# One exponential activation for a sequence in place of two, in an audio-tower block on one core

## The chip, the core and the metric

The kernel runs on one core of a Trainium2 chip. A core has five engines that run side by side, each with its own in-order queue: TensorE (PE, with its weight loads PEld), VectorE (DVE), ScalarE (ACT), GpSimd (POOL) and SyncE (SP), which here only issues DMAs. They are held together by semaphores. The metric is the device time of one execution in microseconds (us); the lower the better.

## What is computed

The input x has 64 sequences of 375 rows of 256 features. Cut to what matters:

```python
y = swapaxes(x, 1, 2)
for _ in range(2):
    y = wavelet_low_pass(y, h0)          # 8 taps, stride 2: 375 rows -> 191 -> 99 rows
h = swapaxes(y, 1, 2)                    # (64, 99, 256)

n = layernorm(h)
q, k, v = rope(n @ Wq.T), rope(n @ Wk.T), n @ Wv.T         # 16 heads of 16
att = softmax(q k^T / 4) per head
h = h + (att @ v) @ Wu.T + bu

n = layernorm(h)
a = relu(s0 * concat(n, -n) @ (+-1 matrix k0)) * 2         # 1024
a = relu(s1 * a @ (+-1 matrix k1)) * 2                     # 1024
out = h + s2 * a @ (+-1 matrix k2)                         # 256
```

After the wavelet a sequence has T = 99 rows. The softmax is over 99 keys, for 16 heads of 64 sequences.

## The kernel before

**Groups.** The 64 sequences are worked on in 16 groups of four (`GB = 4`). While group g goes through its attention, the feed-forward layers of group g - 1 (`layer0`, `layer1`, `layer2_T`) and the wavelet and projections of group g + 1 are done in between. Group 0 has no feed-forward work yet; group 1 is written out in `second()`, groups 2 to 13 run in a hardware loop over `steady()`, group 14 is `steady()` once more, group 15 is `last()`, and a last pass does the feed-forward layers of group 15. The order of the work is written out by hand for each engine; an engine takes its instructions in exactly this order, and a wait holds up all that stands behind it.

**Precision.** Most fp32 products are made from two fp16 parts (a high and a low one): ScalarE writes the high part out of PSUM (`high0`, `high1`, `o_round`, `high_part`, `y1T_copy`, `y2_high`), VectorE subtracts it to get the low one (`low`, `o_lower`, `low_part`, `y1_lower`, `y2_low`).

**Attention of one sequence n.** The scores of its 16 heads lie in `pA`, four PSUM banks of 4 x 99 columns each.
1. `scores` (L538): TensorE writes the scores, keys as columns. It needs the high parts of k (`k_high`) and of q laid out by DMA (`qMh_laid`).
2. `top` (L1821) on VectorE takes the maximum of each row; `max_turn` (L544) turns it; `spread_top` (L1828) spreads it.
3. `scores_T` (L558, L561): TensorE writes the transposed scores minus the maximum into `pA` and signals `st_done`.
4. `exp` (L1312): ScalarE writes `ET = exp(back * pA)` to SBUF. It is called twice, r = 0 for banks 0 and 1 and r = 1 for banks 2 and 3, 99 partitions x 792 columns each, and each call adds 1 to `exp_done`.
5. `attend` (L586): 32 small fp32 matmuls into `pO`, in four quarters q = 0, 2, 1, 3 of eight. Quarters 0 and 2 read the first half of `ET`, quarters 1 and 3 the second.
6. `cut_o` (L1838) and `norm_o` on VectorE transpose and divide; `o_round` (L1319, ScalarE) and `o_lower` (L1711, L1715, VectorE) make the parts; `project` (L595) multiplies by Wu into `pM`. Then `residual`, `stats2`, the power on GpSimd, `center2`, `norm2`, `y2_turn`, `y2_high`, `y2_low` prepare the feed-forward input.

**What comes in ahead for the next group.** `dwt` (L440) is the wavelet of a sequence; `h_copy` (L1203, ScalarE) takes it to SBUF; `stats1` (L1720), the power on GpSimd (L2299) and `center1` (L1730, which writes `nb1`) lead to `norm1` (L1209, ScalarE, writes `y1` and `y1_done`); `y1_turn` (L446) transposes it. `y1_turn` of a later sequence also waits for `o_cut`, since it writes over `pO`. `y1T_copy` (L1225) and `y1_lower` (L1698) make its parts; `values` (L432) makes v. At the end of a group the projections `qk` (L432), `rope` on VectorE (L1800, L1804) and GpSimd (L2337, L2341), and `high_part` (L1305 for q, L1300 for k) prepare the next group's q and k; SP's `lay_high` lays out q with eight DMAs (L323).

**What stands between the two halves on ScalarE.** In the first sequence of groups 1 to 14 it is one `h_copy`. In the second nothing. In the third it is one `high1`. In the fourth of groups 1 to 14 it is `high_part(g + 1, 2)`, `high_part(g + 1, 3)` and a `v_copy`. In group 0 nothing stands there in the first and the last sequence, and `o_round` of the sequence before in sequences 1 and 2. In group 15 only the third sequence has a `high1` there.

**TensorE's order around it in `steady()`** (L927 to L945): `scores_T(g, 0)`, `dwt`, four small pieces of `layer1`, `attend(g, 0)`, `scores(g, 1)`, two pieces, `y1_turn`, `z_turn`, two pieces, `max_turn`, one piece, `values`, `scores_T(g, 1)`. In `first_period` of group 0 it is `scores_T`, `values`, `project` of the sequence before, `dwt`, a few matmuls that keep the clock up, `attend`, `scores`.

Of the kernel before, what the change touches and what calls it, by code (L numbers as in the profile page):

```python
# [21 lines left out]
ACT = mybir.ActivationFunctionType  # L22
# [5 lines left out]
T = (T1 + TAPS - 1) // 2  # L28
# [67 lines left out]
def build(nc, x, h0, Wq, Wk, Wv, Wu, bu, k0, k1, k2, s0, s1, s2, rope_cos, rope_sin, out):  # L96
    with ExitStack() as ctx:
# [281 lines left out]
        def _(pe):  # L379
# [142 lines left out]
            def scores(g, s):  # L522
# [3 lines left out]
                if s == 0:  # L526
                    if not isinstance(g, int) or g:
                        pe.wait_ge(exp_done, 2 * n)
                    pe.wait_ge(k_high, DC * (g + 1))
                    pe.wait_ge(qMh_laid, 16 * HC * (g + 1))  # L530
                else:
                    pe.wait_ge(exp_done, 2 * n)
                cols = slice(s * T, s * T + T)
# [31 lines left out]
            def attend(g, s, front, ahead, again):  # L565
# [15 lines left out]
                for q in (0, 2, 1, 3):  # L581
                    if q < 2:
                        pe.wait_ge(exp_done, 2 * n + q + 1)
                    for j in range(QH):
                        at = (PAIR * (q // 2) + j % PAIR) * T
                        mm = pe.matmul(pO[32 * j:32 * j + 32, BQ * SQ * q:BQ * SQ * q + T], V[0:T, s, q * QH + j, :],  # L586
                                       ET[0:T, PAIR * (q % 2) + j // PAIR, at:at + T], start=True, stop=True)
# [590 lines left out]
        def _(act):  # L1178
# [127 lines left out]

            def exp(n, r, again):
                act.wait_ge(st_done, n + 1)
                if again and r == 0:
                    act.wait_ge(av_done, n)  # L1310
                half = slice(PAIR * r, PAIR * r + PAIR)
                nc.scalar.activation(ET[0:T, half, :], pA[0:T, half, 0:BW], ACT.Exp,  # L1312
                                     scale=back[0:T, 0:1]).then_inc(exp_done, 1)
# [32 lines left out]
            def group(g, attn, front, ahead, ffn):  # L1346
# [28 lines left out]
                def first_period(s):  # L1375
# [4 lines left out]
                    signed_weight(s + 3)  # L1380
                    exp(s, 0, s > 0)
                    if s:
                        o_round(s - 1, s > 1)
                    exp(s, 1, s > 0)
                    if s:
# [10 lines left out]
                def period(s, heads):  # L1396
# [10 lines left out]
                    if s and rows:  # L1407
                        v_copy(n - 1 + GB, s - 1, True, pO)
                    exp(n, 0, s or ffn)
                    exp(n, 1, s or ffn)  # L1410
                    if rows and s < GB - 2:
# [21 lines left out]
                def first_heads(n):  # L1433
                    v_copy(n - 1 + GB, GB - 2, True, pO)
                    h_copy(n + GB + 1, 0, 2, True)
                    o_round(n - 1, True)
                    exp(n, 0, True)
                    exp(n, 1, True)
                    high_part(1, 2, True)
# [20 lines left out]
            def steady(g, ahead):  # L1460
# [20 lines left out]
                y1T_copy(n + GB + 1, 1, g + 1)  # L1481
                exp(n, 0, True)
                h_copy(n + GB + 2, 2, g + 1, True)
                exp(n, 1, True)
                norm1(n + GB + 2, 2)
# [5 lines left out]
                h_copy(n + GB + 3, 3, g + 1, True)  # L1491
                exp(n + 1, 0, True)
                exp(n + 1, 1, True)
                high1(f, 3, True)
# [5 lines left out]
                v_copy(n + GB + 1, 1, True, pO)  # L1500
                exp(n + 2, 0, True)
                high1(f, 4, True)
                exp(n + 2, 1, True)
                high1(f, 5, True)
# [3 lines left out]
                y2_high(n + 1, 1, g, True)  # L1508
                exp(n + 3, 0, True)
                high_part(g + 1, 2, True)  # L1510
                high_part(g + 1, 3, True)
                v_copy(n + GB + 2, 2, True, pO)
                exp(n + 3, 1, True)
                norm2(n + 2, 2, True)
# [7 lines left out]
            def second():  # L1522
                g, n, f, ahead = 1, GB, 0, True
                high1(f, 0, False)
                y1T_copy(n + GB + 1, 1, g + 1)
                exp(n, 0, True)
                h_copy(n + GB + 2, 2, g + 1, True)
                exp(n, 1, True)
                norm1(n + GB + 2, 2)
# [5 lines left out]
                h_copy(n + GB + 3, 3, g + 1, True)  # L1535
                exp(n + 1, 0, True)
                exp(n + 1, 1, True)
                high1(f, 3, False)
# [5 lines left out]
                v_copy(n + GB + 1, 1, True, pO)  # L1544
                exp(n + 2, 0, True)
                high1(f, 4, False)
                exp(n + 2, 1, True)
                high1(f, 5, False)
# [3 lines left out]
                y2_high(n + 1, 1, g, True)  # L1552
                exp(n + 3, 0, True)
                high_part(g + 1, 2, True)
                high_part(g + 1, 3, True)
                v_copy(n + GB + 2, 2, True, pO)
                exp(n + 3, 1, True)
                norm2(n + 2, 2, True)
# [7 lines left out]
            def last():  # L1566
# [15 lines left out]
                high1(f, 0, True)  # L1582
                exp(n, 0, True)
                exp(n, 1, True)
                high1(f, 1, True)
                high1(f, 2, True)
                o_round(n, True)
                exp(n + 1, 0, True)
                exp(n + 1, 1, True)
                high1(f, 3, True)  # L1590
                norm2(n, 0, True)
                y2_high(n, 0, g, True)
                o_round(n + 1, True)
                exp(n + 2, 0, True)
                high1(f, 4, True)
                exp(n + 2, 1, True)
                high1(f, 5, True)
# [3 lines left out]
                y2_high(n + 1, 1, g, True)  # L1601
                exp(n + 3, 0, True)
                exp(n + 3, 1, True)
                norm2(n + 2, 2, True)
# [833 lines left out]
```

## Time and profile before

| | us |
|---|---|
| median of 3 runs | 1023.27 |
| lowest and highest | 1021.44, 1024.72 |
| the profiled execution | 1021.31 |
| its span, first to last instruction | 1019.2 |
| TensorE busy | 948.6 (93%) |
| VectorE busy | 760.9 (75%) |
| ScalarE busy | 463.9 (46%) |
| GpSimd busy | 251.7 (25%) |
| mean granted clock of TensorE, of full speed | 0.987 |

The times in the timelines are us from the start of the span. A row of a timeline has start, length, engine, line, operation, output <- inputs, shapes, a count if several are merged, and in brackets the idle time of the engine before it with what released it. No bracket means that the engine went on without a pause. An instruction can start before the one ahead has ended: lengths overlap at the seams. Group 6 is the stretch from about 404 to 463 us; groups 2 to 13 look alike and are 58.97 us apart.

### The profile page before, as it was taken

The numbers are of one execution on the slowest core, as the hardware profiler recorded it, in microseconds if no ns is written. First come the engines' busy times: TensorE is split into PE (matmuls) and PEld (weight loads), VectorE is DVE, ScalarE is ACT, GpSimd is POOL, SyncE is SP. The second block draws the span as 40 slices with busy tenths as digits, with TensorE's granted clock in tenths as the row PEclk, the third lists the DMA queues.
The fourth block names the chain that finished last, engine by engine and source line by source line (L and its number), as shares of the span: only waits on it lengthen the run. The fifth ranks groups of instructions, "written<-read, shape, count | busy, mean of one in ns | idle before, by whom it ended". The sixth has DMA issues, their size and how long they took to land.

```text
span 1019.2 us, 29450 instructions
## 1 busy us (share of the span) xinstructions
PE 948.6 (93%) x10530; PEld 602.5 (59%) x10530; DVE 760.9 (75%) x1814; ACT 463.9 (46%) x941; POOL 251.7 (25%) x345
## 2 busy tenths in 40 slices
PE   5666999999999999999999999999999999999988
PEld 3443655656566665656566565656656566665556
DVE  6677687877878787777878777777778877786751
ACT  2543445454454445445454545445454544544431
POOL 3423131230414123141402214140221404031000
PEclk9797999999999999999999999999999999999999
DMA  8321301212122121312212131221213121101001
GB/s 228 100 74 37 88 8 50 86 40 77 53 59 57 46 84 39 88 42 61 69 32 84 39 97 35 64 71 31 81 39 97 35 79 38 41 18 30 18 9 41
DMA packets 73227, 60.20 MB, mean 59 GB/s; under 512 B 13600, under 2 KB 73184, under 8 KB 73184
## 3 DMA queue, kind: packets, MB, share of 16 engines
q1 hardware_dynamic: 70784, 58.14, 20.2%
q10 hardware_dynamic: 2400, 1.49, 0.6%
q8 instruction: 27, 0.44, 0.2%
q14 instruction: 16, 0.13, 0.0%
HBM read 33.63 MB, written 6.49 MB: 39 GB/s over the span
## 4 chain that ended last, share of the span: by engine, by line
issue 60%; PE 19%; POOL 14%; DVE 5%; ACT 1%; POOLq 1%; DMA 0%; ACTq 0%; DVEq 0%
PE pF L638 8%; POOL turned L2337 5%; POOL h_bias L2310 3%; POOL roped L2341 2%; POOL rs L2304 2%; POOL rs L2299 2%; PE pF L622 1%; PE pM L595 1%; PE pO L432 1%; PE pA L558 1%; PE pO L586 1%; PE pF L651 1%; PE pO L622 1%; PE pF L675 1%; PE pF L432 1%
## 5 line engine op out<-in xcount | busy, mean ns | idle before, releaser
L638 PE MATMUL pF<-a0h,w 128*128 128x396 f16 x1024 | 339.5, 332 | 4.9 <-DVE turned L1804 4.6
L638 PE MATMUL pF<-a0l,w 128*128 128x396 f16 x1024 | 337.2, 329 | 0.0
L638 PEld LDWEIGHTS pF<-a0h,w 128*128 128x128 f16 x1024 | 99.1, 97 | 83.2 <-issue 14.0
L2304 POOL TENSOR_TENSOR rs<-ve,half 99x1 f32<-99x1 f32 x64 | 35.0, 547 | 411.7 <-DVE ve L1868 411.7
L1312 ACT ACTIVATE ET<-pA,back 99x792 f32<-99x792 f32 x128 | 116.1, 923 | 44.5 <-PE pA L561 44.3
L638 PEld LDWEIGHTS pF<-a0l,w 128*128 128x128 f16 x1024 | 99.8, 97 | 54.6
L1344 ACT ACTIVATE a1h<-pF 128x396 f16<-128x396 f32 x128 | 64.0, 500 | 134.7 <-PE pF L638 134.7
L1821 DVE TENSOR_REDUCE mx<-pA 99x16 f32<-99x1584 f32 x64 | 113.6, 1774 | 0.4 <-PE pA L538 0.4
L2299 POOL TENSOR_TENSOR rs<-ve,half 128x1 f32<-128x1 f32 x64 | 35.4, 554 | 234.7 <-DVE ve L1724 234.7
L1884 DVE SCALAR_TENSOR_TENSOR a1l<-pF,a1h 128x396 f16<-128x396 f32 x128 | 70.1, 557 | 18.5 <-ACT a1h L1344 18.5
L2337 POOL TENSOR_TENSOR turned<-turned,sinT 128x396 f32<-128x396 f32 x64 | 61.5, 961 | 73.9 <-DVE turned L1804 73.9
L651 PE MATMUL pF<-a1h,w 128*128 128x396 f16 x240 | 79.5, 331 | 0.0
L1859 DVE SCALAR_TENSOR_TENSOR h<-pM,back,h_bias 99x256 f32<-99x256 f32 x64 | 30.7, 480 | 64.8 <-PE pM L595 64.8
L651 PE MATMUL pF<-a1l,w 128*128 128x396 f16 x240 | 79.1, 329 | 0.0
L595 PE MATMUL pM<-wuh,oS 128*99 128x256 f16 x256 | 60.9, 278 | 16.0 <-DVE oS L1715 16.0
L2341 POOL TENSOR_TENSOR roped<-roped,turned 128x396 f32<-128x396 f32 x64 | 68.8, 1075 | 5.0
L1209 ACT ACTIVATE y<-h_blk,nb,rs 128x256 f32<-128x256 f32 x64 | 38.4, 600 | 61.0 <-DVE nb L1730 61.0
L1319 ACT CAST oP<-o 128x256 f16<-128x256 f32 x64 | 25.8, 403 | 84.2 <-DVE o L1848 84.2
L595 PE MATMUL pM<-wul,oS 128*99 128x256 f16 x256 | 60.1, 275 | 0.0
L586 PE MATMUL pO<-ET,V 99*32 99x99 f32 x2048 | 58.1, 253 | 0.2 <-ACT ET L1312 0.2
L586 PEld LDWEIGHTS pO<-ET,V 99*32 99x32 f32 x2048 | 43.2, 110 | 21.4 <-issue 16.4
L1698 DVE TENSOR_TENSOR y1l<-pO,y1h 128x200 f16<-128x200 f32 x60 | 21.8, 364 | 37.8 <-ACT y1h L1225 37.3
(204 smaller groups left out, 2049.5 us busy)
## 6 DMA issues: line engine op xcount, KB each, us to landing
X<-in_x_dram SPq DMA_DIRECT2D x128, 128.0 KB, 2.2
X<-in_x_dram SPq DMA_DIRECT2D x64, 112.0 KB, 2.1
h_prev<-h SPq DMA_DIRECT2D x64, 99.0 KB
out_dram<-ob SPq DMA_DIRECT2D x64, 99.0 KB
X<-in_x_dram SPq DMA_DIRECT2D x64, 96.0 KB, 2.1
h_tok<-h_blk SPq DMA_DIRECT2D x192, 25.0 KB
qMl<-ql SPq DMA_DIRECT2D x128, 24.8 KB, 1.9
qMh<-qh SPq DMA_DIRECT2D x124, 24.8 KB, 1.9
```

Source lines behind the costliest of these rows:

```text
L586: mm = pe.matmul(pO[32 * j:32 * j + 32, BQ * SQ * q:BQ * SQ * q + T], V[0:T, s, q * QH + j, :], ET[0:T, PAIR * (q % 2) + j // PAIR, at:at ...
L595: mm = pe.matmul(pM[0:T, 0:D], oS[:, q, 0:T], part[:, q, :], start=(q == 0 and part is wuh), stop=(q == NQ - 1 and part is wul))
L638: mm = pe.matmul(pF[m % 2][:, 0:N], w1[:, c, m * 128:(m + 1) * 128], part[:, c, :], start=(c == 0 and part is a0h), stop=(c == C1 - 1 and ...
L651: mm = pe.matmul(pF[r][:, 0:N], w2[:, c, r * 128:(r + 1) * 128], part[:, c, :], start=(c == 0 and part is a1h), stop=(c == C2 - 1 and part ...
L1312: nc.scalar.activation(ET[0:T, half, :], pA[0:T, half, 0:BW], ACT.Exp, scale=back[0:T, 0:1]).then_inc(exp_done, 1)
L1344: nc.scalar.activation(a1h[:, m, :], pF[m % 2][:, 0:N], ACT.Relu).then_inc(hi1, 1)
L1821: nc.vector.tensor_reduce(mx[0:T, :].rearrange("p (j i) -> p j i", j=RT)[:, :, 0:BH], pA[0:T, :, 0:BW].rearrange("p j (i t) -> p j i t", i ...
L1884: nc.vector.scalar_tensor_tensor(al[:, m, :], p[:, 0:N], 0.0, ah[:, m, :], ALU.max, ALU.subtract).then_inc(lo, 1)
L2299: nc.gpsimd.tensor_tensor(rs1[:, :], ve1[:, :], half[:, :], ALU.pow).then_inc(rstd1, 1)
L2304: nc.gpsimd.tensor_tensor(rs2[0:T, :], ve2[0:T, :], half[0:T, :], ALU.pow).then_inc(rstd2, 1)
L2337: nc.gpsimd.tensor_tensor(tv, tv, sinT[:, i % 2, :].unsqueeze(1).to_broadcast([128, GB, T]), ALU.mult).then_inc(sin_done, 1)
L2341: nc.gpsimd.tensor_tensor(roped[:, i, :], roped[:, i, :], turned[:, i, :], ALU.add).then_inc(rk_done if i < 2 else rq_done, 1)
```

## The change

`exp` loses its half index: one activation reads all four banks (99 x 1584) and adds 1 to `exp_done`. In each place where ScalarE's order has the two calls, one call stands in the place of the first, and what stood between them follows it. TensorE's waits count one for each sequence: `scores` waits for n in place of 2n, `attend` waits once, ahead of quarter 0, in place of once ahead of quarter 0 and once ahead of quarter 1. What is computed stays the same. The parts for `second()` and `last()` repeat those of `steady()` and are left out here:

```diff
@@ scores
-                        pe.wait_ge(exp_done, 2 * n)
+                        pe.wait_ge(exp_done, n)
...
@@ attend
                 for q in (0, 2, 1, 3):
-                    if q < 2:
-                        pe.wait_ge(exp_done, 2 * n + q + 1)
+                    if q == 0:
+                        pe.wait_ge(exp_done, n + 1)
...
-            def exp(n, r, again):
+            def exp(n, again):
                 act.wait_ge(st_done, n + 1)
-                if again and r == 0:
+                if again:
                     act.wait_ge(av_done, n)
-                half = slice(PAIR * r, PAIR * r + PAIR)
-                nc.scalar.activation(ET[0:T, half, :], pA[0:T, half, 0:BW], ACT.Exp,
+                nc.scalar.activation(ET[0:T, :, :], pA[0:T, :, 0:BW], ACT.Exp,
                                      scale=back[0:T, 0:1]).then_inc(exp_done, 1)
...
@@ first_period
-                    exp(s, 0, s > 0)
+                    exp(s, s > 0)
                     if s:
                         o_round(s - 1, s > 1)
-                    exp(s, 1, s > 0)
...
@@ steady
-                exp(n, 0, True)
+                exp(n, True)
                 h_copy(n + GB + 2, 2, g + 1, True)
-                exp(n, 1, True)
                 norm1(n + GB + 2, 2)
...
-                exp(n + 1, 0, True)
-                exp(n + 1, 1, True)
+                exp(n + 1, True)
...
-                exp(n + 2, 0, True)
+                exp(n + 2, True)
                 high1(f, 4, True)
-                exp(n + 2, 1, True)
                 high1(f, 5, True)
...
-                exp(n + 3, 0, True)
+                exp(n + 3, True)
                 high_part(g + 1, 2, True)
                 high_part(g + 1, 3, True)
                 v_copy(n + GB + 2, 2, True, pO)
-                exp(n + 3, 1, True)
                 norm2(n + 2, 2, True)
```

## Rows read from the trace of the kernel before

**Rows 1.** The page, parts 1 and 4: busy time by engine; the chain by engine.

```profile
PE 948.6 (93%) x10530; PEld 602.5 (59%) x10530; DVE 760.9 (75%) x1814; ACT 463.9 (46%) x941; POOL 251.7 (25%) x345
...
issue 60%; PE 19%; POOL 14%; DVE 5%; ACT 1%; POOLq 1%; DMA 0%; ACTq 0%; DVEq 0%
```

**Rows 2.** Costliest groups (page, part 5); timeline of ScalarE, last sequence: start, length.

```profile
L1312 ACT ACTIVATE ET<-pA,back 99x792 f32<-99x792 f32 x128 | 116.1, 923 | 44.5 <-PE pA L561 44.3
...
966.45 1.73 ACT L1312 ACTIVATE ET<-pA,back 99x792 f32<-99x792 f32 x2 [0.50 <-PE pA L561]
```

**Rows 3.** Groups of ScalarE's instructions: count | busy us, mean ns | idle, releaser.

```profile
L1209 ACT ACTIVATE y<-h_blk,nb,rs 128x256 f32<-128x256 f32 x64 | 38.4, 600 | 61.0 <-DVE nb L1730 61.0
...
L1251 ACT ACTIVATE w<-k_raw,sgn 128x1024 f16<-128x1024 uint8 x6 | 7.3, 1237 | 2.5 <-DVE sgn L1651 2.5
```

**Rows 4.** Timeline of ScalarE, group 6, first sequence: start, length, line [idle before].

```profile
408.50 0.92 ACT L1312 ACTIVATE ET<-pA,back 99x792 f32<-99x792 f32 x1 [0.71 <-PE pA L561]
409.32 0.36 ACT L1203 COPY h_blk<-pO 128x256 f32<-128x256 f32 x1
409.57 0.93 ACT L1312 ACTIVATE ET<-pA,back 99x792 f32<-99x792 f32 x1
411.60 0.60 ACT L1209 ACTIVATE y<-h_blk,nb,rs 128x256 f32<-128x256 f32 x1 [1.10 <-DVE nb L1730]
```

**Rows 5.** Timeline of TensorE, group 6, the same stretch.

```profile
410.39 0.89 PE L586 MATMUL pO<-ET,V 99*32 99x99 f32 x32
...
412.89 0.38 PE L446 MATMUL pO<-ident,y 128*128 128x128 f32 x2
...
415.64 0.27 PE L432 MATMUL pO<-wTh,y1h 128*99 128x256 f16 x1
...
416.39 0.29 PE L558 MATMUL pA<-qMh,kh 32*99 32x198 f16 x4
```

**Rows 6.** Timeline of VectorE, group 6, the same stretch.

```profile
411.48 0.70 DVE L1838 STREAM_TRANSPOSE oB<-pO 128x512 f32<-128x512 f32 x1
...
414.63 0.36 DVE L1698 TENSOR_TENSOR y1l<-pO,y1h 128x200 f16<-128x200 f32 x1
415.17 0.57 DVE L1828 TENSOR_TENSOR mB<-pA,row_mask 128x396 bf16<-128x396 f32 x1 [0.18 <-PE pA L544]
```

**Rows 7.** Timelines of ScalarE and TensorE, group 6, fourth sequence and group 7's start.

```profile
441.89 0.53 ACT L1305 ACTIVATE qh<-roped 128x396 f16<-128x396 f32 x1 [0.38 <-POOL roped L2341]
...
449.28 0.40 PE L538 MATMUL pA<-kh,qMh 32*99 32x99 f16 x16 [0.40 <-ACT kh L1300]
...
450.87 0.28 PE L595 MATMUL pM<-wuh,oS 128*99 128x256 f16 x1 [0.42 <-DVE oS L1715]
```

**Rows 8.** Timelines of ScalarE and TensorE, group 0, sequences 1 and 2.

```profile
59.05 0.39 ACT L1319 CAST oP<-o 128x256 f16<-128x256 f32 x1
...
60.70 0.31 PE L595 MATMUL pM<-wuh,oS 128*99 128x256 f16 x1 [1.73 <-DVE oS L1715]
...
72.00 0.28 PE L595 MATMUL pM<-wuh,oS 128*99 128x256 f16 x1 [1.83 <-DVE oS L1715]
```

**Rows 9.** Timelines of VectorE and TensorE, group 1.

```profile
118.93 0.36 DVE L1698 TENSOR_TENSOR y1l<-pO,y1h 128x200 f16<-128x200 f32 x1
...
119.44 0.27 PE L432 MATMUL pO<-wTh,y1h 128*99 128x256 f16 x1
```

**Rows 10.** Timelines of ScalarE, TensorE and its weight loads, last group.

```profile
938.16 1.73 ACT L1312 ACTIVATE ET<-pA,back 99x792 f32<-99x792 f32 x2 [1.01 <-PE pA L561]
...
939.48 1.01 PE L586 MATMUL pO<-ET,V 99*32 99x99 f32 x32
...
968.24 0.33 PEld L586 LDWEIGHTS pO<-ET,V 99*32 99x32 f32 x16 [0.39 <-ACT ET L1312]
```

**Rows 11.** Busy time by engine in stretches of group 0; PEclk is TensorE's granted clock.

```profile
70.28:73.70 3.42, 1.70 (x24) 1.61 (x28) 1.71 (x4) 1.46 (x4) 0.00 (x0) 1.00 0.43 124
...
83.94:87.35 3.41, 3.41 (x12) 1.46 (x10) 2.55 (x8) 1.21 (x3) 3.29 (x5) 0.50 0.02 5
```

More of the change, by code:

```diff
@@ L531, in scores @@
                 else:
-                    pe.wait_ge(exp_done, 2 * n)
+                    pe.wait_ge(exp_done, n)
                 cols = slice(s * T, s * T + T)
@@ L1408, in period @@
                         v_copy(n - 1 + GB, s - 1, True, pO)
-                    exp(n, 0, s or ffn)
-                    exp(n, 1, s or ffn)
+                    exp(n, s or ffn)
                     if rows and s < GB - 2:
@@ L1481, in steady @@
                 y1T_copy(n + GB + 1, 1, g + 1)
-                exp(n, 0, True)
+                exp(n, True)
                 h_copy(n + GB + 2, 2, g + 1, True)
-                exp(n, 1, True)
                 norm1(n + GB + 2, 2)
@@ L1525, in second @@
                 y1T_copy(n + GB + 1, 1, g + 1)
-                exp(n, 0, True)
+                exp(n, True)
                 h_copy(n + GB + 2, 2, g + 1, True)
-                exp(n, 1, True)
                 norm1(n + GB + 2, 2)
@@ L1535, in second @@
                 h_copy(n + GB + 3, 3, g + 1, True)
-                exp(n + 1, 0, True)
-                exp(n + 1, 1, True)
+                exp(n + 1, True)
                 high1(f, 3, False)
@@ L1544, in second @@
                 v_copy(n + GB + 1, 1, True, pO)
-                exp(n + 2, 0, True)
+                exp(n + 2, True)
                 high1(f, 4, False)
-                exp(n + 2, 1, True)
                 high1(f, 5, False)
@@ L1552, in second @@
                 y2_high(n + 1, 1, g, True)
-                exp(n + 3, 0, True)
+                exp(n + 3, True)
                 high_part(g + 1, 2, True)
@@ L1556, in second @@
                 v_copy(n + GB + 2, 2, True, pO)
-                exp(n + 3, 1, True)
                 norm2(n + 2, 2, True)
@@ L1582, in last @@
                 high1(f, 0, True)
-                exp(n, 0, True)
-                exp(n, 1, True)
+                exp(n, True)
                 high1(f, 1, True)
@@ L1587, in last @@
                 o_round(n, True)
-                exp(n + 1, 0, True)
-                exp(n + 1, 1, True)
+                exp(n + 1, True)
                 high1(f, 3, True)
@@ L1593, in last @@
                 o_round(n + 1, True)
-                exp(n + 2, 0, True)
+                exp(n + 2, True)
                 high1(f, 4, True)
-                exp(n + 2, 1, True)
                 high1(f, 5, True)
@@ L1601, in last @@
                 y2_high(n + 1, 1, g, True)
-                exp(n + 3, 0, True)
-                exp(n + 3, 1, True)
+                exp(n + 3, True)
                 norm2(n + 2, 2, True)
```

## The prediction

> **What bounds the kernel now.** I read the engine totals first: TensorE is busy 948.6 of 1019.2 us and ScalarE 463.9 [rows 1]. Then the chain that ended last: 60% of it is "issue", time in which the engine waited for nothing, and 19% is PE; ACT has 1% [rows 1]. The kernel is bound by TensorE's queue, which runs in order. ScalarE's own time is worth nothing; what counts is when one of its results comes later than TensorE's turn for it. The reader should see in the timelines which instructions of TensorE have an idle time and a releaser beside them (they are late already) and which start without one (they have slack, and how much can be read off).
>
> **What the change saves on ScalarE.** There are 128 exponentials of 99x792 in the trace, 923 ns each, in 64 pairs [rows 2]. Two back to back end 1.73 us after the first began [rows 2], so about 0.11 us of the second is hidden already. The trace has no exponential over 1584 columns. The nearest rows for a slope are the two Identity activations with a pointer scale and a pointer bias: 256 columns took 600 ns and 1024 took 1237 ns [rows 3], 637/768 = 0.83 ns a column. Estimate: 0.922 + 792 x 0.00083 = 1.58 us for the long one, and 1.58 - 0.10 = 1.48 us until the next instruction starts, where the half lets the next start after 0.82 us (408.50 to 409.32, [rows 4]). Bounds: no fixed cost saved, 2 x 0.82 = 1.64 us until the next starts and 1.73 in length; or 0.1 us less than I take, 1.38. I take 1.48, since those rows are of the same engine and kind. A pair thus costs 0.15 us less of ScalarE, 64 x 0.15 = 9.6 us, all off the path.
>
> The Trainium skill ("ScalarE: Activation LUTs", Rules for kernel authors) budgets some 0.3 us for each ACTIVATE plus 0.83 ns an element; alone, that would give back about 64 x 0.3 = 19 us of ScalarE's time. The same page (section What ACT_TABLE_LOAD costs) says that neighbours overlap by about 93 ns, which speaks against a part of this gain. This trace agrees: 1.73 us for two of 0.92. By the page the long one is 0.186 + 0.093 + 1.32 = 1.60 us, an estimate that would leave the sum below as it is.
>
> **What moves.** In about half of the sequences something stood between the halves; it now waits 1.48 instead of 0.82 us after the exponentials' start: 0.66 us later (bounds 0.56 and 0.82). The second half's place is free, but what stood behind it was waiting for something else: after 409.57 the next one has 1.10 us of idle for VectorE [rows 4]. No DMA is moved except through what follows.
>
> *First sequence of a group, 14 groups (1 to 14), the rows repeat in each.* The copy h_copy at 409.32 moves to 409.98. VectorE's statistics, GpSimd's power and VectorE's nb follow it directly (norm1 at 411.60 waited 1.10 us for nb), so norm1 goes from 411.60-412.20 to 412.26-412.86 [rows 4], and VectorE's transpose cut_o, in order behind nb, from 411.48-412.18 to 412.14-412.84 [rows 6]. y1_turn of TensorE waits for both and starts at 412.89 with no idle before it [rows 5]. A released TensorE starts 0.06 us after the releaser's end (966.45 + 1.73 = 968.18 [rows 2], and 968.24 [rows 10]): 412.92 for norm1, 412.90 for cut_o. Delay 0.03 us; some TensorE waits look a little longer, so I take 0.07 and keep 0 and 0.19 + 0.04 (step 0.82: 413.08 against 412.89, and y1_lower below) as bounds. On VectorE the 0.66 us goes on: y1_lower from 414.63-414.99 to 415.29-415.65, spread_top from 415.17 to 415.57-416.14 [rows 6]. `values` at 415.64 + 0.07 needs the first (415.65 + 0.06 = 415.71: just met), scores_T at 416.39 needs the second (met) [rows 5]. Attend at 410.39 [rows 5] now waits for the whole exponential, 408.50 + 1.58 + 0.06 = 410.14: met. Thirteen groups x 0.07 = 0.9 us.
>
> *Group 1* has less work between y1_turn and `values`: y1_lower at 118.93-119.29 goes to 119.59-119.95, and `values`, at 119.44 without idle, can't start before 120.01: 0.57 us [rows 9]. I take 0.6.
>
> *Second sequence*: the halves are neighbours, nothing is pushed. *Third*: one high1 stands between; it ends later by 0.66 us, ahead of the wait of its successor. Nothing. *Fourth*: high_part(2) and (3), which feed the eight qMh DMAs on SP's queue. The second of them, at 441.89, had waited 0.38 us for GpSimd [rows 7], so at most 0.66 - 0.38 = 0.28 us is left, and the DMAs start that much later. The scores of the next group (449.28) may wait 0.28 us more, but project behind them waits 0.42 us for VectorE anyway [rows 7]: cover 0.42, cost 0. If that cover were gone it would be 13 x 0.28 = 3.6 us. What is queued on SP behind them, the loads of x and the row copies of the next group, moves as much; they are for later groups. v_copy already stood ahead of the second half and is not moved.
>
> *Group 0* is the expensive place. There o_round stands between the halves of sequences 1 and 2, and TensorE waits for what comes of it: o_round at 59.05, then o_lower and the transpose on VectorE, then project at 60.70 after 1.73 us of idle, and at 72.00 after 1.83 us [rows 8]. Everything behind is downstream of project. 2 x 0.66 = 1.3 us, in full.
>
> *Last group*: attend can't start on half the result any more. At 939.48 it began before the pair was through [rows 10]; now it begins at 938.16 + 1.58 + 0.06 = 939.80 and loses its small inner stall (1.01 us in place of 0.89 for a free one [rows 10 and 5]): 0.2 us. At the end of the group the second half was released at 968.24 [rows 10]; now all 32 matmuls start at 966.45 + 1.58 + 0.06 = 968.09 and end 0.2 us later, ahead of a wait for another chain: 0.
>
> **Sum.** 0.9 + 0.6 + 1.3 + 0.2 = +3.0 us on the profiled execution (1021.31 us, of which the span is 1019.2). That is 2 us below the median of the runs, 1023.27; I add the same to the median: 1026.3 us. With the upper bounds (0.23 x 13 = 3.0, group 1 0.8, 2 x 0.82 = 1.6, end 0.4) it is +5.8, with the lower (0, 0.45, 1.1, 0.1) +1.6.
>
> **The rivals.**
> (a) *The fixed cost is not saved, the stall repeats in each group* (slower than no change). The long activation takes as long as the pair, and y1_turn stalls by 0.2 us 13 times: +5.8 us, 1029.1. For it: y1_turn's slack is only 412.89 - 412.20 = 0.69 us against a shift of 0.66 to 0.82 [rows 4, 5]. Against it: the slope of [rows 3]. It decides from a shift of about 0.7 us. 22%.
> (b) *The clock falls once more in group 0.* TensorE waits 0.66 us longer twice, in a part where it idles already. From 70.28 it was busy 1.70 of 3.42 us and kept the full clock (1.00, 2.4 GHz); in 83.94 to 87.35 it had the half one (0.50, 1.2 GHz) after a spell with idle time [rows 11]. A half-clock stretch more over work like that of 70.28 adds about its busy 1.7 us: +4.7, 1028.0; in the other direction the whole sequence may lie more luckily, 1.7 us less, +1.3. Each 12%; the lucky one goes with "same".
> (c) *ScalarE's time is path time.* Then all that a pair saves comes off the end: 64 x 0.15 us = -9.6 us, 1013.7. For it speaks only that ScalarE is in the middle of each handover; against it ACT's 1% of the chain [rows 1]. 3%. The Trainium skill's budget of a cost for each ACTIVATE (same page, Rules for kernel authors) points this way.
> (d) *All slack holds in the first sequences and the moved steps of group 0 are caught up*: 0 to +1.5 us, 1023 to 1024.8. Against it: the idle of 1.73 us before project. 8%.
>
> **How the numbers follow.** My forecast, the sum, has 43% and its own range is 1024.8 to 1027.9. The range for 8 in 10 takes in the lucky clock, most of (d), with half of the spread of the runs shown (1021.44 to 1024.72) below it, and (a): 1022.6 to 1029.8. A difference of 0.3% (3.07 us) is about what a measurement of this kernel can tell from none. The forecast lies 0.1 us inside of that, so its chance splits: 24% same, 19% slower. With (a) 22, (b) 12 of slower, slower has 53%; same has 24 + 12 + 8 = 44%; faster 3%.
>
> **What would show it.** One exponential of 99x1584 of 1.58 us, 64 times. h_copy starts 1.48 us after it, y1_turn stalls by under 0.1 us with ACT's y or VectorE's oB as its releaser, groups 2 to 13 are each longer by about 0.07 us. `values` of group 1 waits for y1l. project of sequences 0 and 1 has idle times of 2.4 and 2.5 us. The scores of a new group wait longer and the project behind them less. It would be wrong if the long activation took 1.73 us, if the stall before y1_turn showed in each group, or if the granted clock in group 0 had another number of half-speed stretches.

## The result, and the profile after

| | before | after |
|---|---|---|
| median of 7 runs, us | 1023.27 (1020.72 to 1024.72) | 1029.89 (1027.02 to 1031.14) |
| profiled execution, us | 1021.31 | 1029.89 |
| its span, us | 1019.2 | 1027.6 |
| ScalarE busy, us | 463.9 | 452.5 |

The ratio of after to before is 1.0062, with a 95% interval of 1.0043 to 1.0080: slower by 0.6%. The forecast of 1026.3 us (+3.0) had the sign right and less than half of the size, and the median of 1029.89 lies just above the upper end of its range, 1029.8. (The ratio times the median of before gives 1029.6, just inside.)

The page of after: the engine totals, the chain by engine, and the exponentials among the costliest groups of instructions.

```profile
PE 952.9 (93%) x10530; PEld 605.6 (59%) x10530; DVE 760.4 (74%) x1814; ACT 452.5 (44%) x877; POOL 251.7 (24%) x345
...
issue 60%; PE 18%; POOL 14%; DVE 4%; ACT 1%; POOLq 1%; DMA 0%; ACTq 0%; DVEq 0%
...
L1311 ACT ACTIVATE ET<-pA,back 99x1584 f32<-99x1584 f32 x64 | 101.2, 1582 | 44.4 <-PE pA L561 44.1
```

ScalarE has 11.4 us less to do, and the long exponential takes 1.58 us, as estimated. The chain looks as in [rows 1]: ScalarE had 1% of it and has 1%. Saved work was not on the path.

To see where the 8.4 us of the two profiled spans lie, I took the start of the first activation that writes `a0h` in each of the groups 1 to 15 and in the last pass (102.54 us in before, 105.51 in after), and subtracted. A step is how much longer a group was than in before. The steps come from one profiled execution of each kernel, the medians and ratios from all its runs. The experiments ran later than after did, and on two different chips, so kernels are best compared by their ratios; each ratio is to runs of before on the same chip, whose medians were 1022.7 to 1023.7 us.

| kernel (experiments below) | up to group 1 | group 1 | each of 2 to 13 | 14 | 15 | median, us | ratio to before (95%) |
|---|---|---|---|---|---|---|---|
| after | 2.97 | 2.14 | 0.16 to 0.21 | 0.64 | 0.41 | 1029.89 | 1.0062 |
| group 0 in halves | 1.88 | 1.58 | 0.18 to 0.22 | 0.90 | 0.42 | 1028.51 | 1.0049 (1.0036 to 1.0063) |
| first sequences in halves | 1.75 | 0.30 | -0.01 to 0.02 | 0.22 | 0.43 | 1025.69 | 1.0029 (1.0018 to 1.0041) |
| h_copy on VectorE | 1.50 | 0.30 | -0.10 to -0.21 | 1.91 | 0.41 | 1023.30 | 1.0006 (0.9993 to 1.0020) |
| o_round first | -0.42 | 1.58 | 0.19 to 0.23 | 0.21 | 0.43 | 1025.72 | 1.0027 (1.0017 to 1.0038) |
| two activations, after's order | 1.86 | 1.90 | 0.32 to 0.43 | 2.48 | 0.72 | 1034.74 | 1.0124 (1.0109 to 1.0139) |
| fourth sequences in halves | 3.70 | 1.27 | 0.18 to 0.21 | 0.49 | 0.43 | 1028.87 | 1.0044 (1.0032 to 1.0056) |
| before, h_copy on VectorE | 1.70 | 0.67 | -0.08 to -0.13 | 0.01 | -0.02 | 1020.96 | 0.9985 (0.9975 to 0.9994) |
| before, o_round first | -0.85 | 0.71 | 0.00 to 0.03 | 0.03 | 0.00 | 1021.26 | 0.9972 (0.9961 to 0.9982) |
| before, both | -2.11 | 0.67 | -0.09 to -0.23 | 0.00 | 0.00 | 1020.66 | 0.9970 (0.9958 to 0.9982) |
| combined, split h_copy | -1.39 | 0.81 | -0.02 to 0.01, one 0.41 | 0.73 | 0.13 | 1021.31 | 0.9989 (0.9977 to 1.0000) |
| combined, h_copy on VectorE | -1.39 | 0.67 | -0.09 to -0.33 | 1.77 | 0.13 | 1021.03 | 0.9977 (0.9965 to 0.9988) |
| the same, fourth in halves too | -0.78 | 0.31 | -0.08 to -0.19 | 0.02 | 0.14 | 1020.46 | 0.9972 (0.9962 to 0.9983) |

One warning for the first column: the eighth kernel of the table has before's code in group 0, and its profiled execution is 1.70 us later there. That is how far two executions of the same group 0 lie apart, and the profiled execution of before is 2 us below its median. Within one execution the steps of groups 3 to 13 agree within 0.05 us; that of group 2 can differ from them by more (0.41 against 0.00 in the first of the combined kernels).

**Groups 2 to 13.** Timelines of after, group 6, first sequence: ScalarE, then TensorE.

```profile
414.38 1.58 ACT L1311 ACTIVATE ET<-pA,back 99x1584 f32<-99x1584 f32 x1 [0.71 <-PE pA L561]
415.86 0.36 ACT L1203 COPY h_blk<-pO 128x256 f32<-128x256 f32 x1
418.14 0.60 ACT L1209 ACTIVATE y<-h_blk,nb,rs 128x256 f32<-128x256 f32 x1 [1.92 <-DVE nb L1714]
...
416.02 0.33 PE L638 MATMUL pF<-a0l,w 128*128 128x396 f16 x1
416.47 0.89 PE L586 MATMUL pO<-ET,V 99*32 99x99 f32 x32
...
418.96 0.38 PE L446 MATMUL pO<-ident,y 128*128 128x128 f32 x2
```

h_copy starts 1.48 us after the exponential, as forecast (0.82 in [rows 4]). It ends at 416.22. Attend starts at 416.47, which is 6.08 us later than in [rows 5], while everything from the start of the group to the matmul ahead of it is 5.89 later: 0.19 us are lost here. The exponential was through at 415.96, half a microsecond before. y1_turn, where I had put the loss, is 6.07 later: it lost nothing more. The line that I had not read is the wait ahead of attend in the code, `pe.wait_ge(h_copied, n + GB + 3)` (L572): attend writes `pO` over the wavelet that h_copy reads. This h_copy is the very one that moved behind the long exponential.

The overlooked wait alone doesn't make 0.19 us. Before the change attend started 0.71 us after this copy's end (409.68), and 0.66 us of delay leaves 0.05. With the 0.06 us that I had taken from a release to the start it would have lost 0.01. In the loop it started 0.24 us behind the copy. In groups 1 and 14, which stand outside the loop, it started 0.10 us behind it. Timelines of after, group 14: ScalarE, then TensorE.

```profile
888.91 0.36 ACT L1203 COPY h_blk<-pO 128x256 f32<-128x256 f32 x1
...
889.37 0.89 PE L586 MATMUL pO<-ET,V 99*32 99x99 f32 x32
...
892.00 0.41 PE L446 MATMUL pO<-ident,y 128*128 128x128 f32 x2
```

Against before, attend lost 0.04 us here and y1_turn another 0.14 (881.99 and 884.48 in before): the wait that I had priced does cost, where attend doesn't cost first. In the loop y1_turn starts 0.22 us after norm1's end at 418.74. So both waits are tight, both come from the late h_copy, and no run parts one from the other.

**The fourth sequence** held in groups 2 to 13. Timelines of after, group 6: ScalarE, TensorE.

```profile
447.72 0.94 ACT L1305 ACTIVATE qh<-roped 128x396 f16<-128x396 f32 x2
...
455.34 0.40 PE L538 MATMUL pA<-kh,qMh 32*99 32x99 f16 x16 [0.39 <-ACT kh L1300]
...
456.92 0.28 PE L595 MATMUL pM<-wuh,oS 128*99 128x256 f16 x1 [0.41 <-DVE oS L1699]
```

Both idle times are those of [rows 7] within 0.01 us. But at the end of groups 1 and 14 the same `scores` found no cover. Timeline of TensorE, groups 1 and 14:

```profile
159.87 0.40 PE L538 MATMUL pA<-kh,qMh 32*99 32x99 f16 x16 [1.78 <-DMA qMh<-qh]
...
929.14 0.40 PE L538 MATMUL pA<-kh,qMh 32*99 32x99 f16 x16 [2.04 <-DMA qMh<-qh]
```

In before these two waited 0.38 and 1.05 us, for ScalarE's kh. From the matmul ahead of `scores` to the project behind it this costs 0.87 us in group 1 and 0.45 in group 14.

**Group 0 and the last group.** Timelines of after: ScalarE and TensorE in group 0, then both in group 15.

```profile
59.05 1.58 ACT L1311 ACTIVATE ET<-pA,back 99x1584 f32<-99x1584 f32 x1 [1.49 <-PE pA L561]
60.53 0.39 ACT L1318 CAST oP<-o 128x256 f16<-128x256 f32 x1
...
62.19 0.31 PE L595 MATMUL pM<-wuh,oS 128*99 128x256 f16 x1 [1.74 <-DVE oS L1699]
...
74.14 0.28 PE L595 MATMUL pM<-wuh,oS 128*99 128x256 f16 x1 [2.48 <-DVE oS L1699]
...
947.85 0.89 PE L586 MATMUL pO<-ET,V 99*32 99x99 f32 x32 [0.33 <-ACT ET L1311]
...
976.41 0.89 PE L586 MATMUL pO<-ET,V 99*32 99x99 f32 x32 [0.69 <-ACT ET L1311]
```

The second project of group 0 waits 2.48 us where it waited 1.83 [rows 8]: the 0.66 us in full. Before the first, TensorE ran `values` at the half clock, so its idle time hardly grew; it starts 1.49 us later all the same, 0.82 of it from an exponential that started late (at 59.05, in before at 58.23) and 0.66 from the order.

### The profile page after: what moved, and what is told of

It is laid out like the page before. It is cut to its first block, busy times and chain, and to the rows that moved or that the text cites. A ratio compares the mean times of both kernels' runs of the same rounds, so it can differ in the third digit from the quotient of the medians.

```text
span 1027.6 us, 29266 instructions
## 1 busy us (share of the span) xinstructions
PE 952.9 (93%) x10530; PEld 605.6 (59%) x10530; DVE 760.4 (74%) x1814; ACT 452.5 (44%) x877; POOL 251.7 (24%) x345
## 3 DMA queue, kind: packets, MB, share of 16 engines
q10 hardware_dynamic: 2400, 1.49, 0.6%
## 4 chain that ended last, share of the span: by engine, by line
issue 60%; PE 18%; POOL 14%; DVE 4%; ACT 1%; POOLq 1%; DMA 0%; ACTq 0%; DVEq 0%
PE pF L638 7%; POOL turned L2321 5%; POOL h_bias L2294 3%; POOL roped L2325 2%; POOL rs L2288 2%; POOL rs L2283 2%; PE pF L622 1%; PE pM L595 1%; PE pA L558 1%; PE pO L432 1%; PE pO L586 1%; PE pF L651 1%; PE pO L622 1%; PE pM L622 1%; PE pF L675 1%
## 5 line engine op out<-in xcount | busy, mean ns | idle before, releaser
L1311 ACT ACTIVATE ET<-pA,back 99x1584 f32<-99x1584 f32 x64 | 101.2, 1582 | 44.4 <-PE pA L561 44.1
L586 PEld LDWEIGHTS pO<-ET,V 99*32 99x32 f32 x2048 | 44.4, 111 | 23.5 <-issue 23.3
L1216 ACT ACTIVATE y<-h,nb,rs 99x256 f32<-99x256 f32 x64 | 38.1, 595 | 31.6 <-DVE nb L1858 31.4
```

The costliest lines, as they stand in the source:

```text
L1311: nc.scalar.activation(ET[0:T, :, :], pA[0:T, :, 0:BW], ACT.Exp, scale=back[0:T, 0:1]).then_inc(exp_done, 1)
```

## The experiments

Theory T after this reading: the loss of each steady group comes from the place of h_copy, for which attend waits; that of group 0 from the place of o_round; that of groups 1 and 14 from the late qMh. Rivals: the end of the long exponential itself, what it holds in PSUM, or the clock.

**1. Group 0 in halves.** The changed kernel, with o_round between two halves again in sequences 1 and 2 of group 0. `exp_part(s, r, ...)` is before's `exp`; `attend` waits for each half (the diffs below don't show these waits).

```diff
-                    exp(s, s > 0)
                     if s:
+                        exp_part(s, 0, True)
                         o_round(s - 1, s > 1)
+                        exp_part(s, 1, True)
+                    else:
+                        exp(s, False)
```

> The changed kernel, but in sequences 1 and 2 of group 0 the two halves are back with o_round between them and a wait for each half. Theory T (the loss is made of group 0's late o_round, a stall of attend in each group behind h_copy, which now stands behind the long exponential and for which attend waits, and smaller steps in groups 1, 14 and 15): this kernel is 1.3 to 3 us faster than the changed one (1.3 us for the two moved o_rounds, the rest is what the granted clock does in group 0), so about 1027.5 us; the idle before project of sequence 0 and 1 goes back to 1.7 and 1.8 us; the stall of 0.19 us in each of groups 2 to 13 stays. Rival R (the loss in group 0 is the clock's own play and has nothing to do with o_round): same time as the changed kernel, 1029.9 us, and the first layer0 output still 3 us late.

Measured: ratio 1.0049 where after has 1.0062, 1.3 us less; the medians differ by 1.4 us. The intervals of the two ratios overlap, so the times alone don't show it. Timeline of TensorE:

```profile
61.38 0.31 PE L598 MATMUL pM<-wuh,oS 128*99 128x256 f16 x1 [1.23 <-DVE oS L1713]
...
72.69 0.28 PE L598 MATMUL pM<-wuh,oS 128*99 128x256 f16 x1 [1.83 <-DVE oS L1713]
```

The second wait is back at 1.83, and the two projects are 11.31 us apart, as in before (11.30), where after has 11.95. The waits thus give the forecast price of group 0, 1.3 us, and the times don't speak against it. The first column of the table agrees: the four kernels with after's group 0 (after, numbers 2 and 3, and the first of number 9) reach group 1 by 1.50 to 3.70 us later than before does, 2.5 in the mean, the two with before's by 0 and 1.70, 0.9 in the mean.

**2. First sequences in halves.** In the first sequence of groups 1 to 14, h_copy stands between two halves again.

```diff
-                exp(n, True)
+                exp_part(n, 0, True)
                 h_copy(n + GB + 2, 2, g + 1, True)
+                exp_part(n, 1, True)
```

> The changed kernel, but in the first sequence of groups 1 to 14 the two halves are back with h_copy between them and a wait for each half. Theory T: groups 2 to 13 lose their 0.19 us each (2.2 us), group 1 its step of 0.5 us before values, so 2.8 us faster than the changed kernel, about 1027.1 us; group 0's delay stays. Rival R2 (the 0.19 us come from the single wait of attend and not from what stands before it): the period of a group stays at 59.16 us in part.

Measured: 1025.69 us, ratio 1.0029. The steps of groups 2 to 13 are 0.00. It is 3.4 us below after by the ratios where 2.8 was expected; in group 1 the wait for qMh fell too, from 1.78 to 0.43 us. Timelines of ScalarE and TensorE, group 6:

```profile
411.38 0.36 ACT L1206 COPY h_blk<-pO 128x256 f32<-128x256 f32 x1
...
412.45 0.78 PE L589 MATMUL pO<-ET,V 99*32 99x99 f32 x25
```

h_copy is through at 411.74 and attend starts in its turn. (The row has 25 of the 32 matmuls; the others are missing from the trace.) This undoes the order and the length at once; the next run and number 5 part them.

**3. h_copy on VectorE.** The long exponential everywhere; in the first sequence of groups 1 to 14 VectorE makes the copy, ahead of its stats1.

```diff
                 exp(n, True)
-                h_copy(n + GB + 2, 2, g + 1, True)
...
+                dve.wait_ge(dwt_done, n + GB + 3)
...
+                nc.vector.tensor_copy(h_blk[:, 2, :], pO[:, 0:D]).then_inc(h_copied, 1)
                 stats1(n + GB + 2, 2)
```

> The changed kernel with the long exponential everywhere, but the h_copy of the first sequence of groups 1 to 14 is made by VectorE, ahead of its statistics, and no longer stands behind the exponential. Attend's data are as late as in the changed kernel, but the copy for which it also waits is early. Theory T: attend of the first sequence starts with no extra idle, the period of groups 2 to 13 goes from 59.16 back to 58.97 us, 2.8 us faster than the changed kernel, about 1027.1 us. Rival R3 (attend is late since the long exponential's end comes too close to its turn): the 0.19 us a group stay and the time is that of the changed kernel less 0.5 us, 1029.4.

Measured: 1023.30 us, ratio 1.0006. Timelines of VectorE and TensorE, group 6:

```profile
410.54 0.43 DVE L2089 COPY h_blk<-pO 128x256 f32<-128x256 f32 x1
...
411.66 0.89 PE L586 MATMUL pO<-ET,V 99*32 99x99 f32 x32
```

The long exponential stays and the stall is gone: it was the copy's place, not the exponential's end. This refutes the rival that attend waits for `ET`. It gained more than expected (5.7 us by the ratios, not 2.8): groups 2 to 13 are 0.11 us shorter than in before, and the transfer wait of group 1 fell from 1.78 to 0.82 us. Up to group 1 it was 1.5 us ahead of after, with the same code. Group 14 paid 1.9 us; numbers 6 and 9 take that up.

**4. o_round first.** In group 0, o_round goes ahead of the long exponential.

```diff
-                    exp(s, s > 0)
                     if s:
                         o_round(s - 1, s > 1)
+                    exp(s, s > 0)
```

> The changed kernel, but in sequences 1 and 2 of group 0 o_round stands ahead of the long exponential and not behind it. Theory T: project comes 1.48 us earlier than in the changed kernel, twice, 0.8 us earlier than in the kernel before; with the clock as it was about 3 us faster than the changed kernel, 1026.9 us. Rival: attend then waits for the exponential or the clock takes it back, no gain over the kernel with the two halves back in group 0.

Measured: 1025.72 us, ratio 1.0027, 3.6 us less than after by the ratios and 4.2 by the medians. Taking back the order of before gave 1.3 to 1.4; the rest is a gain that before's order did not have (number 7).

**5. Two activations in after's order.** Nothing but the length: the single call becomes two activations back to back, with one signal.

```diff
-                nc.scalar.activation(ET[0:T, :, :], pA[0:T, :, 0:BW], ...).then_inc(exp_done, 1)
+                nc.scalar.activation(ET[0:T, 0:PAIR, :], pA[0:T, 0:PAIR, 0:BW], ...)
+                nc.scalar.activation(ET[0:T, PAIR:2 * PAIR, :], ...).then_inc(exp_done, 1)
```

> The changed kernel's order and its single wait, but each sequence's exponentials are again two activations back to back. It tells the price of the order from the price of the length: h_copy of the first sequence then ends 0.15 us later than in the changed kernel (two take 1.73 us in place of 1.58). Theory T (attend of the first sequence stalls because it waits for this h_copy, and the stall grows one for one with its end): the step of groups 2 to 13 goes from 0.19 to 0.19 + 0.15 = 0.34 us, 12 x 0.15 = 1.8 us more; group 0 two times 0.15 = 0.3, groups 1 and 14 together 0.3: about 2.4 us above the changed kernel. Rival R (the length of the long activation itself is what matters, for instance because it holds four PSUM banks at a time): the same time as the changed kernel or less. Rival R2 (the stall has a ceiling, since another wait behind it takes it up): under 1 us above it.

Measured: 1034.74 us, ratio 1.0124. The steps of groups 3 to 13 are 0.32 to 0.36, mean 0.34, the number of theory T. This refutes the rivals that the length or the hold on PSUM is what costs, and that another wait caps the stall. Timelines of ScalarE and TensorE, group 6:

```profile
414.56 0.91 ACT L1313 ACTIVATE ET<-pA,back 99x792 f32<-99x792 f32 x1
415.36 0.37 ACT L1203 COPY h_blk<-pO 128x256 f32<-128x256 f32 x1
...
415.98 0.89 PE L586 MATMUL pO<-ET,V 99*32 99x99 f32 x32 [0.27 <-ACT h_blk L1203]
```

Now the wait is long enough for the profile to name it: attend was released by h_blk of L1203. So the long activation is good for this kernel once its order is given: 1.0124 against 1.0062. What cost time was the order. The total is 4.9 us above after by the medians and 6.3 by the ratios, not 2.4. In its profiled execution, which is only 2.6 us above after's, group 14 has a step 1.8 us larger than in after: there the granted clock fell as in number 6. The rest of the surplus is not explained.

**6. Everything that had cost, taken away.** After with o_round first, the first sequence of the last group in halves, and h_copy either on VectorE (first) or between halves (second). The edits are those of numbers 2 to 4; in the last group the two halves stand back to back.

> All causes found so far taken away from the changed kernel together: o_round ahead of the long exponential in group 0, VectorE does the h_copy in the first sequence of groups 1 to 14, and the first sequence of the last group has its two halves again with both waits. The other 61 sequences keep the long one. Theory T (the costs are separate and add up): group 0 -0.4, group 1 +0.3, groups 2 to 13 12 x -0.11 = -1.3, group 14 between 0 and 1.9, last group 0.2: -1.2 us against the kernel before, a ratio of 0.9988, or +0.7 us if the transfer of the row copies lands late in group 14 once more. Rival R (TensorE's clock takes back what is gained, since its half-speed stretches in group 0 are spread anew): +1 us or more.

> As the one before, but h_copy stays on ScalarE between two halves, as in the kernel before: only group 0 has o_round first. Theory T: group 0 -0.4, group 1 +0.3, groups 2 to 13 0.00, group 14 0.2, last group 0.2: +0.3 us against the kernel before, no measurable difference, a ratio of 1.000. Rival R (with o_round first, group 1 costs 1.6 us as it did in that run alone, because a transfer lands 3 us and not 2 us after its start): +1.6 us, a ratio of 1.0016.

Measured: 1021.03 us, ratio 0.9977, and 1021.31 us, 0.9989. Both are at or below before, as theory T had it; the separate costs are separate. Both are 0.11% lower than expected: up to group 1 they are 1.4 us ahead of before where I had taken 0.4. In the first, group 14 lost 1.77 us. Its timeline of TensorE, and the busy time by engine in the stretch that follows (PEclk is the number before the last two):

```profile
919.15 0.40 PE L539 MATMUL pA<-kh,qMh 32*99 32x99 f16 x16 [1.84 <-DMA qMh<-qh]
...
920.61 0.42 PE L598 MATMUL pM<-wuh,oS 128*99 128x256 f16 x1
920.82 0.42 PE L598 MATMUL pM<-wul,oS 128*99 128x256 f16 x1
...
920.60:924.00 3.40, 3.40 (x14) 2.06 (x13) 1.39 (x6) 0.00 (x0) 0.72 (x2) 0.50 0.02 5
```

After the idle 1.84 us TensorE was given 1.2 GHz for 3.4 us, and project's matmuls start 0.21 us apart where they start 0.11 apart at 2.4 GHz.

**7. Before, with o_round first.** One edit to the kernel before, that of number 4, the two halves behind it.

> The kernel before with one edit: in group 0, o_round of the sequence before stands ahead of both halves and not between them. Theory T (project of group 0 waits for o_round, so it comes 0.8 us earlier in two sequences): about 1.6 us less than the kernel before, a ratio of 0.9984. In the three runs that have this order with the long exponential group 0 was 0.4 to 1.4 us shorter than before. Rival R (what is saved is given back, since the exponential, attend and the next sequence come later by the 0.3 us of o_round): within 0.3 us of the kernel before.

Measured: 1021.26 us, ratio 0.9972 (0.9961 to 0.9982): 0.28% faster than before, rather more than the 1.6 us expected. The projects of group 0 wait 0.95 and 1.05 us in place of 1.73 and 1.83.

**8. Before, with h_copy on VectorE, and with both.** No long exponential in either.

> The kernel before with its halves and its two waits; only the h_copy between the halves of the first sequence of groups 1 to 14 is done by VectorE ahead of stats1. In the run with VectorE's copy and the long exponential, groups 2 to 13 were each 0.11 us shorter than in the kernel before. Theory T (that gain comes from the copy's place alone): steps of -0.11 us here too, 12 x 0.11 = 1.3 us less than the kernel before in sum. Rival R (the gain needs the long exponential, which leaves ScalarE earlier in the fourth sequence): steps of 0.00 and the same time as the kernel before.

> The kernel before with two edits of order and no long exponential at all: o_round first in group 0 and h_copy on VectorE in the first sequence of groups 1 to 14. It is the counterpart of the combination with long exponentials. Theory T (the gain of the combinations is that of the order; the long exponential gives TensorE nothing, since ScalarE is not on its path): the two edits add up, -1.5 and -1.5 us, a ratio of 0.997, the same as the best combination with long exponentials within 0.1%. Rival R (the long exponential has a share in the gain): 0.1% or more slower than that combination.

Measured: 1020.96 us, 0.9985; with both 1020.66 us, 0.9970. The 0.11 us of each steady group comes with the copy's place alone. It is gained at one point, a dwt near 446 us, which in both traces starts 0.15 us after the end of VectorE's `turned`; and VectorE's `ve` ahead of that starts 0.28 us after `mv` does in place of 0.41 (443.28 and 443.69 in before). Timeline of VectorE, the kernel with h_copy moved, group 6:

```profile
445.25 0.18 DVE L1864 BATCH_NORM_AGGREGATE mv<-st 99x2 f32<-99x6 f32 x1
445.53 0.15 DVE L1866 TENSOR_SCALAR ve<-mv 99x1 f32<-99x1 f32 x1
```

Why is open. With both, the gain is 0.30%, not the sum of 0.15 and 0.28, though the intervals leave room for it.

**9. The fourth sequences in halves.** First in after, alone; then in the first kernel of number 6.

```diff
-                exp(n + 3, True)
+                exp_part(n + 3, 0, True)
                 high_part(g + 1, 2, True)
                 high_part(g + 1, 3, True)
                 v_copy(n + GB + 2, 2, True, pO)
+                exp_part(n + 3, 1, True)
```

> The changed kernel with one part undone: in the fourth sequence of groups 1 to 14 the exponentials are two halves again, with both waits, and high_part(2), high_part(3) and v_copy stand between them as before. In the changed kernel these high parts come 0.24 us later, and with them the eight transfers of qMh, for which scores waits at the end of groups 1 and 14. Theory T (there, where project behind it has too little cover, the moved high parts cost time): the step of group 14 goes from 0.64 to 0.2 to 0.4 us, that of group 1 from 2.14 to 1.3 to 1.9, groups 2 to 13 keep their 0.19: 0.5 to 1.3 us below the changed kernel. Rival R (the wait comes only from how long the transfers take in one execution or another, whatever their start): no difference from the changed kernel.

> The combination with VectorE's h_copy, o_round first in group 0 and the last group's first sequence in halves, and also the fourth sequence of groups 1 to 14 in halves. In that combination group 14 alone was 1.77 us longer than in the kernel before: scores waited 1.84 us for qMh, and the granted clock fell behind it for 3.4 us. Theory T (the moved high parts make the wait long enough for the clock to fall): the step of group 14 goes from 1.77 to 0.0 to 0.3 us and the half-clock stretch near 931 us is gone: about 1.6 us less, 1019.4 us, a ratio of 0.996. Rival R (the wait is a matter of the transfers alone): the stretch stays, a ratio of 0.998 as without this part.

Measured: 1028.87 us (1.0044), 1 us below after by the medians and 1.8 by the ratios, whose intervals overlap; and 1020.46 us (0.9972), 0.6 us below its counterpart, less than forecast and within what the runs can tell. In after's group 1 the transfer wait is gone and the step falls from 2.14 to 1.27; in group 14 it stays, 1.89 us of it. In the second kernel the step of group 14 falls from 1.77 to 0.02. There the wait is 1.59 us and the clock stays. That is what theory T wants, but the length of this wait doesn't decide alone: after waited 2.04 us at this place, number 1 waited 2.30, and the second kernel of number 6 waited 2.34, and all three kept 2.4 GHz.

```profile
919.38 0.40 PE L539 MATMUL pA<-kh,qMh 32*99 32x99 f16 x16 [1.59 <-DMA qMh<-qh]
...
920.90:924.30 3.40, 3.22 (x24) 2.12 (x21) 1.90 (x6) 0.77 (x2) 1.23 (x2) 1.00 0.02 5
```

The trace of `qMh` says more of group 1. The first line is after (all transfers of the ten microseconds before `scores`), the second the run with the fourth sequences in halves.

```profile
DMA to landing us min/median/max: 1.9/1.9/3.3
```

```profile
DMA to landing us min/median/max: 1.9/1.9/2.0
```

One of the eight took 3.3 us in place of 1.9. Between 156.4 and 157.6 us in after, and not in the other kernel, the DMA queues carry one packet of q8, the instruction queue. The queues in that stretch of after (packets, MB, share of the engines' time):

```profile
q1 hardware_dynamic: 93, 0.05, 19.1%
q8 instruction: 1, 0.02, 6.6%
```

So the halves helped in group 1 perhaps by moving the transfers off this neighbour. That the packet is the cause is argued, not shown: in group 14 such a packet lies in the last eleven microseconds ahead of `scores` in each kernel I looked at, with a longest landing of 2.0 us in before and 3.0 in after, and no run moved it alone.

The late landing is not tied to the long exponential or to the moved high parts either. The kernel before with h_copy on VectorE (number 8) has both as in before, and its slowest transfer landed after 2.8 us in group 1 and 2.4 in group 14. Nor does it need to be the last of the eight: in group 14 of after it was the second, and the fourth was issued 1.44 us after the third (924.56 and 923.12), where in before it is 0.63. The first was issued 0.26 us late against TensorE, the last 1.08.

**The fastest** are the kernel before with both edits of order (0.9970) and the changed kernel with all its costs removed (0.9972). Within the intervals, 0.1% to either side, they are the same, so the long exponential gives no gain that these runs can tell; the order gives 0.3%.

## Why the prediction came out as it did

- *The long exponential, and what starts behind it*: 1.58 and 1.48 us forecast, 1.582 and 1.48 measured. Rival (a), no fixed cost saved, fell. Number 5 is that rival made real, and it cost 1.24%, 12.7 us by the ratio and 11.8 by the medians, where I had 5.8 for it: I had the steady groups at 0.2 us each, and they took 0.34. The Trainium skill's figure ("ScalarE: Activation LUTs", Rules for kernel authors: some 0.3 us for each ACTIVATE) would give 19 us of ScalarE time back, an estimate. The profile shows 11.4: two of 0.92 us already took 1.73 together, so a pair gives back 0.15.
- *The first sequence: the step that failed.* "Attend at 410.39 now waits for the whole exponential ... met" took the exponential to be attend's only wait. Attend also waits for h_copied, and h_copy now ends at 416.22 in after; attend comes 0.24 us behind that. The second fault is in the size: "A released TensorE starts 0.06 us after the releaser's end" came from one row of the last group, and in the loop it took 0.24 us behind h_copy and 0.22 behind norm1. With 0.06 even the overlooked wait would have cost 0.01 us. With 0.22, y1_turn alone would have come to 412.86 + 0.22 = 413.08, also 0.19 us late, an estimate from group 6's rows. In groups 1 and 14 it did lose 0.13 and 0.14. The cost is 0.19 us in each of 12 groups, 2.2 us in place of 0.9. The total of the term lay inside my bounds (3.0 us) by luck: their upper end came from a longer shift of 0.82 us, not from a slower release.
- *Group 1*: forecast 0.6. Its step of 2.14 has 0.66 us at its start from a half-clock stretch over other work, about 0.6 from the waits of the first sequence (as forecast, in more places than `values`), and 0.87 from the late qMh.
- *The fourth sequence*: the 0.42 us of cover held in groups 2 to 13, and I carried that row to the others. I had said what a lost cover would cost, but counted the 13 groups as alike. Groups 1 and 14 lost it: 0.87 and 0.45 us, more than the 0.25 us by which the first transfers start later there, because one landed late as well. Why it did stays open.
- *Group 0*: 1.3 us forecast, 1.3 by the waits, and 1.4 by the medians of number 1. The idle times of 2.4 and 2.5 us are 2.40 and 2.49 in numbers 2 and 3, whose group 0 is after's; in after itself the clock shifted the first.
- *The last group*: 0.2 forecast; attend came 0.28 later, with 0.1 from elsewhere.
- *The clock, rival (b)*: the sign that I had named, another number of half-speed stretches in group 0, did show, but it is a poor sign. Up to group 1 the half-clock stretches add up to 27.3 us in before and 47.8 in after, but again 27.3 in number 2, with the same group 0 as after, and 44.4 in number 4, which is faster than after. The sum of such stretches doesn't tell the price; what TensorE has to do in them does. Of the 2.97 us up to group 1 the order has about 1.4; the rest is no more than two executions of one and the same group 0 differ by.
- *Rival (c)*, ScalarE's time as path time, fell: 11.4 us less of it, and slower.

Worked out anew: 2.2 + 1.4 (group 0) + 2.1 (group 1) + 0.6 (14) + 0.4 (15) = 6.7 us, where the medians differ by 6.6. This close fit is in part luck: the ratio's interval is 4.4 to 8.2 us, the two profiled executions differ by 8.6, and group 0 alone varies by more than 1 us from one to another. The forecast of 3.0 lacks 1.3 for the first sequence (the overlooked wait and the slower release), 1.3 for the late transfers, 0.7 for the clock in group 1 and 0.4 in small differences of groups 0, 14 and 15.

## What to carry to other kernels

Before an instruction is moved behind a longer one, list every wait on its signal, those that guard a buffer against being written over too, and check each reader's slack; a reader named by the data flow is not the only one. Where the slack left is 0.05 us, take the time from a release to the start from rows of the same place: here it was 0.10 us outside the loop and 0.24 inside. A cover read in one group counts for the groups that look alike, and not for the first and last of them. Where fusing two operations forces what stood between them to move, try it ahead of them or on another engine first: here the order was worth 0.3%, and the fusion nothing that could be told.

## What the runs showed of the hardware

- A wait that is met late costs TensorE a varying amount. In after, attend of the first sequence starts 0.24 us after h_copy's end in groups 2 to 13, which run in the hardware loop, and 0.10 us in groups 1 and 14 outside it; y1_turn starts 0.22 and 0.14 us after norm1's end. The row that I had extrapolated from had 0.06 us [rows 2, 10]. What makes the difference no run shows.
- A transfer of qMh lands in 1.9 us, and in most of the executions the slowest of the eight took 2.4 to 3.3 us in group 1 or 14.
- The wait of `scores` for qMh in group 14 was followed by 3.4 us at 1.2 GHz in three kernels (idle 1.84, 2.02 and 2.14 us) and not in five others with a wait as long (1.83, 1.89, 2.04, 2.30 and 2.34 us). Where the clock fell, the group was 1.8 to 2.5 us longer than in before, in those five 0.2 to 0.9.
